# Six of eight transposes of h move from TensorE and ScalarE to DMA transposes issued by SyncE

### What does this kernel compute?

```python
def fp4_quant_dequant(x):          # blocks of 16 along the last dim
    scale = max(max|block| / 6, 1e-12)
    return _GRID[searchsorted(_MID, |x / scale|)] * sign(x) * scale

def fp4_linear(x, w):
    return einsum('bsk,nk->bsn', fp4_quant_dequant(x), fp4_quant_dequant(w))

# x [16, 512, 256], ctx [16, 64, 256], w_gate and w_up [704, 256], w_down [256, 704]
x = x + softmax(layernorm(x) @ ctx.T) @ ctx
z = layernorm(x)
h = silu(fp4_linear(z, w_gate)) * fp4_linear(z, w_up)
x = x + fp4_linear(h, w_down)
```

### What was edited?

For tiles 0 to 5, SyncE issues one DMA transpose of the whole 128 x 1408 float16 buffer `h_hl[n % 2]` into `hT[n % 2]`, once both halves are written and, from tile 2 on, once `down(n - 2)` has released `hT`. PE's transposes and ACT's copies of these tiles are gone; tiles 6 and 7 keep them. `down(n)` waits for the landing (`hT_loaded[n]`). DVE's writes of `h_hl` for tile n, from n = 2 on, wait for the landing of transpose n - 2, where they waited for PE's transposes. The stores of the first three pairs are put between and behind the transposes in SyncE's order. The wait of PE's first transpose of h for the saved weights goes to `down(0)` as well.

```diff
--- before.py
+++ after.py
@@ -67,6 +67,7 @@
     chunks_of = [(b - a, ZB) for a, b in GU] + [(1, HB)] * KC
     FIRST_CHUNKS = GU[0][1] // 2
     GU_BLOCKS, ALL_BLOCKS = CH * ZB, sum(blocks_of)
+    BY_DMA = 6
 
     with ExitStack() as stack:
         def sb(name, shape, dtype=F32):
@@ -206,6 +207,7 @@
         h_mag_ready, h_grid_ready = sem("h_mag_ready"), sem("h_grid_ready")
         h_sum_ready = sem("h_sum_ready")
         h_hi_ready, h_lo_ready, hT_ready, hT_saved = sem("h_hi_ready"), sem("h_lo_ready"), sem("hT_ready"), sem("hT_saved")
+        hT_loaded = [sem(f"hT_loaded{n}") for n in range(BY_DMA)]
         down_ready = sem("down_ready")
 
         block = stack.enter_context(nc.Block())
@@ -352,10 +354,27 @@
             load_xT(3)
 
 
-            for q in range(PAIRS - 1):
+            def transpose_h(n):
+                sp.wait_ge(h_hi_ready, n + 1)
+                sp.wait_ge(h_lo_ready, n + 1)
+                if n >= 2:
+                    sp.wait_ge(down_ready, n - 1)
+                sp.dma_start_transpose(out=hT[n % 2][:], in_=h_hl[n % 2][:].rearrange("p h f -> p (h f)")).then_inc(hT_loaded[n], 16)
+
+            def store_rows(q):
                 for t in range(PAIR):
                     sp.wait_ge(rows_ready[PAIR * q + t], 1)
                 sp.dma_start(out[q], x1[q][:]).then_inc(rows_stored, 16)
+
+            transpose_h(0)
+            transpose_h(1)
+            transpose_h(2)
+            transpose_h(3)
+            transpose_h(4)
+            store_rows(0)
+            transpose_h(5)
+            store_rows(1)
+            store_rows(2)
             for t in range(PAIR):
                 sp.wait_ge(rows_ready[PAIR * (PAIRS - 1) + t], 1)
                 sp.dma_start(out[PAIRS - 1][:, t, :], x1[PAIRS - 1][:, t, :]).then_inc(rows_stored, 16)
@@ -590,7 +609,7 @@
                 act.activation(h_mag_view(), h[n % 2][:], ACT.Abs, scale=ROUNDER).then_inc(h_mag_ready, 1)
 
             def save_hT(n, part):
-                act.wait_ge(hT_ready, 2 * n + part + 1)
+                act.wait_ge(hT_ready, 2 * (n - BY_DMA) + part + 1)
                 if n >= 2:
                     act.wait_ge(down_ready, n - 1)
                 chunks = hT_chunks(part)
@@ -692,30 +711,18 @@
             z_magnitude(3)
             silu_of_gate(4, 0)
             silu_of_gate(4, 1)
-            save_hT(0, 0)
-            save_hT(0, 1)
             h_magnitude(3)
-            save_hT(1, 0)
-            save_hT(1, 1)
             save_zT(3)
             silu_of_gate(5, 0)
             silu_of_gate(5, 1)
             silu_of_gate(6, 0)
             h_magnitude(4)
-            save_hT(2, 0)
-            save_hT(2, 1)
             silu_of_gate(6, 1)
             h_magnitude(5)
             silu_of_gate(7, 0)
             silu_of_gate(7, 1)
-            save_hT(3, 0)
-            save_hT(3, 1)
-            save_hT(4, 0)
             h_magnitude(6)
-            save_hT(4, 1)
-            save_hT(5, 0)
             h_magnitude(7)
-            save_hT(5, 1)
             save_hT(6, 0)
             save_hT(6, 1)
             save_hT(7, 0)
@@ -983,7 +990,7 @@
                 dve.wait_ge(h_grid_ready, n + 1)
                 dve.wait_ge((h_scale_hi_ready, h_scale_lo_ready)[hl], n + 1)
                 if n >= 2:
-                    dve.wait_ge(hT_ready, 2 * (n - 1))
+                    dve.wait_ge(hT_loaded[n - 2], 16)
                 dve.tensor_tensor(rows_of_pairs(h_hl[n % 2][:, hl, :], 1), rows_of_pairs(h_grid[n % 2][:], 1),
                                   over_pairs((h_scale_hi, h_scale_lo)[hl][:, n], 1),
                                   ALU.mult).then_inc((h_hi_ready, h_lo_ready)[hl], 1)
@@ -1346,10 +1353,10 @@
 
             def transpose_h(n, part):
                 pe.wait_ge(h_lo_ready if part else h_hi_ready, n + 1)
-                if n == 0:
+                if n == BY_DMA:
                     pe.wait_ge(wT_saved, GU_B + DN_B)
                 else:
-                    pe.wait_ge(hT_saved, 2 * (n - 1) + part + 1)
+                    pe.wait_ge(hT_saved, 2 * (n - 1 - BY_DMA) + part + 1)
                 for m, ch in enumerate(hT_chunks(part)):
                     last = pe.transpose(hT_bank(part)[:, m * P:(m + 1) * P],
                                         h_hl[n % 2][:].rearrange("p h f -> p (h f)")[:, ch * P:(ch + 1) * P], ident16[:])
@@ -1358,10 +1365,14 @@
             def down(n):
                 if n == 0:
                     pe.wait_ge(zT_saved, PAIRS)
+                    pe.wait_ge(wT_saved, GU_B + DN_B)
                 else:
                     pe.wait_ge(rows_ready[n - 1], 1)
                 for part in range(2):
-                    pe.wait_ge(hT_saved, 2 * n + part + 1)
+                    if n < BY_DMA:
+                        pe.wait_ge(hT_loaded[n], 16)
+                    else:
+                        pe.wait_ge(hT_saved, 2 * (n - BY_DMA) + part + 1)
                     for ch in hT_chunks(part):
                         last = pe.matmul(down_view(n), hT[n % 2][:, ch, :], wd[:, ch, :], start=(ch == 0), stop=(ch == HC - 1))
                         if ch < LC:
@@ -1415,16 +1426,10 @@
             gate_and_up(4, 0)
             gate_and_up(4, 1)
             gate_and_up(4, 2)
-            transpose_h(0, 0)
-            transpose_h(0, 1)
-            transpose_h(1, 0)
             gate_and_up(5, 0)
             gate_and_up(5, 1)
-            transpose_h(1, 1)
             transpose_z(3)
             gate_and_up(5, 2)
-            transpose_h(2, 0)
-            transpose_h(2, 1)
             down(0)
             gate_and_up(6, 0)
             gate_and_up(6, 1)
@@ -1433,15 +1438,9 @@
             gate_and_up(7, 0)
             gate_and_up(7, 1)
             gate_and_up(7, 2)
-            transpose_h(3, 0)
-            transpose_h(3, 1)
             down(2)
-            transpose_h(4, 0)
-            transpose_h(4, 1)
-            transpose_h(5, 0)
             down(3)
             down(4)
-            transpose_h(5, 1)
             transpose_h(6, 0)
             down(5)
             transpose_h(6, 1)
```

### What did one profiled run look like?

One profiled execution on the slowest core, in us unless ns is written; L12 is line 12 of the kernel. 1 busy time (PEld: TensorE's weight loads), 2 busy tenths in 40 slices (PEclk: granted clock), 3 DMA queues, 4 the chain that ended last, 5 costly groups with the idle time before them and its releaser, 6 DMA issues.

```text
span 108.2 us, 1809 instructions; the slowest of 8 cores (106.1 to 108.2 us)
## 1 busy us (share of the span) xinstructions
PE 85.2 (79%) x552; PEld 56.1 (52%) x552; DVE 90.4 (84%) x229; ACT 67.1 (62%) x143; POOL 42.8 (40%) x69
## 2 busy tenths in 40 slices
PE   0054469639989979979797969799999997799980
PEld 0053349326867953434545444448656477576650
DVE  0435699999999999559999999999999999798901
ACT  4007499579899889345779756967266172754230
POOL 6053249647870510640360493930165705710000
PEclk9999999999999999999999999999999999999999
DMA  3799995000000000000000000000000200020211
GB/s 84 176 304 294 281 330 202 0 0 3 3 0 0 0 6 0 0 0 0 0 0 0 6 3 3 0 0 6 0 0 0 97 0 0 6 97 0 97 48 48
DMA packets 2968, 5.67 MB, mean 52 GB/s; under 512 B 336, under 2 KB 720, under 8 KB 2960
## 3 DMA queue, kind: packets, MB, share of 16 engines
q1 hardware_dynamic: 2960, 5.57, 16.6%
HBM read 4.52 MB, written 1.05 MB: 51 GB/s over the span
## 4 chain that ended last, share of the span: by engine, by line
PE 63%; DVE 14%; ACT 8%; issue 6%; DMA 5%; SPq 1%; DVEq 0%; ACTq 0%
PE gu_ps L1343 23%; PE down_ps L1366 10%; PE down_ps L1369 6%; PE mag_ps L1260 6%; PE mag_ps L1241 5%; DMA ctxT<-ctxT_dram 5%; PE hT_ps L1295 4%; PE hT_ps L1354 3%; DVE h L919 3%; PE gu_ps L1229 2%; ACT hT L597 2%; ACT silu L581 2%; DVE x L995 1%; PE mag_ps L1251 1%; PE down_ps L1324 1%
## 5 line engine op out<-in xcount | busy, mean ns | idle before, releaser
L1343 PE MATMUL gu_ps<-wgu,zT 128*128 128x512 f16 (+1 forms) x144 | 32.5, 381 | 3.7 <-DVE h L919 2.8
L1343 PEld LDWEIGHTS gu_ps<-wgu,zT 128*128 128x128 f16 x144 | 14.0, 101 | 19.7 <-issue 5.1
L406 POOL TENSOR_TENSOR h<-h,h_inv 128x704 f32<-128x704 f32 x7 | 11.0, 1565 | 20.4 <-DVE h_inv L933 20.4
L1366 PE MATMUL down_ps<-wd,hT 128*128 128x256 f16 x88 | 16.7, 274 | 1.2 <-DVE x L995 0.8
L597 ACT ACTIVATE hT<-hT_ps 128x640 f16<-128x640 f16 (+1 forms) x16 | 11.5, 754 | 6.4 <-PE hT_ps L1354 6.1
L581 ACT ACTIVATE silu<-gu_ps,gu_exp 128x256 f32<-128x256 f32 (+1 forms) x16 | 8.6, 554 | 10.1 <-PE gu_ps L1343 10.0
L393 POOL TENSOR_TENSOR w_v<-w_v,w_inv 128x1024 f32<-128x1024 f32 (+2 forms) x5 | 9.9, 1980 | 6.7 <-DVE w_inv L764 6.7
L1369 PE MATMUL down_ps<-wd,hT 128*128 128x256 f16 (+1 forms) x48 | 11.4, 274 | 0.0
L741 DVE TENSOR_REDUCE w_scale<-w_v 128x32 f32<-128x512 f32 (+3 forms) x6 | 5.5, 913 | 6.8 <-DMA w_v<-w_gu_dram 6.8
L387 POOL TENSOR_TENSOR ln_rstd<-ln_vareps,minus_half 128x2 f32<-128x2 f32 x8 | 5.9, 740 | 11.2 <-DVE ln_vareps L729 11.2
L1366 PEld LDWEIGHTS down_ps<-wd,hT 128*128 128x128 f16 x88 | 7.9, 98 | 3.7 <-DVE x L995 1.8
(11 more groups left out here) (117 smaller groups left out, 175.2 us busy)
## 6 DMA issues: line engine op xcount, KB each, us to landing
x_in<-x_dram SPq DMA_DIRECT2D x4, 256.0 KB, 9.2
xT_in<-xT_dram SPq DMA_DIRECT2D x4, 256.0 KB, 9.6
out_dram<-x SPq DMA_DIRECT2D x3, 256.0 KB, 2.2
w_v<-w_dn_dram SPq DMA_DIRECT2D x2, 352.0 KB, 9.2
w_v<-w_gu_dram SPq DMA_DIRECT2D x2, 256.0 KB, 3.3
w_v<-w_gu_dram SPq DMA_DIRECT2D x1, 512.0 KB, 6.6
w_v<-w_gu_dram SPq DMA_DIRECT2D x1, 384.0 KB, 7.9
out_dram<-x SPq DMA_DIRECT2D x2, 128.0 KB, 1.9
```

The costliest lines, as they stand in the source:

```text
L406: pool.tensor_tensor(v, v, over_h_blocks(h_inv[:, n]), ALU.mult).then_inc(h_v_ready[n], 1)
L1343: last = pe.matmul(gu_ps[:, a * P:b * P], zT[q][:, t, zh, c, :], wgu[:, wh, c, a * P:b * P], start=(i == 0), stop=(i == len(steps) - 1))
L1366: last = pe.matmul(down_view(n), hT[n % 2][:, ch, :], wd[:, ch, :], start=(ch == 0), stop=(ch == HC - 1))
```

### How long did it take before?

| | before |
|---|---|
| time, median of 3 (lowest to highest) | 110.48 us (109.73 to 111.24) |
| span of the profiled execution, slowest of 8 cores | 108.2 us (cores 106.1 to 108.2) |
| PE busy | 85.2 us (79%) |
| DVE busy | 90.4 us (84%) |
| ACT busy | 67.1 us (62%) |
| POOL busy | 42.8 us (40%) |
| DVE busy from 76 to 84 us | 7.76 of 8.00 us |
| PE busy from 76 to 84 us | 8.00 of 8.00 us |
| granted TensorE clock, every core | 1.000 |

### What was predicted before the run?

VectorE was taken to bound the kernel. The larger of two shifts, 2L - 6.6 = 3.0 us at L = 4.8 us, less 0.7 us of recovered VectorE idle time, gave +2.3 us: 112.8 us, range 109.2 to 118.5.

### What happened to the run time?

The edit cost 2.9% of the run time.

| | before | after |
|---|---|---|
| time, median of 4 (lowest to highest) | 110.27 us (109.73 to 111.24) | 113.94 us (113.11 to 114.46) |
| ratio, with its 95% interval | | 1.029 (1.024 to 1.034) |
| span of the profiled execution, slowest core | 108.2 us | 111.9 us |
| PE, DVE, ACT busy on that core | 85.2, 90.4, 67.1 us | 83.4, 90.1, 59.4 us |
| granted TensorE clock, by core | 1.000 | 0.969 to 0.985 |

The kernel became slower by 2.9%, about 3.2 us; the medians of all executions, in the first row, lie 3.7 us apart, because the ratio leaves out executions in which one die was over 1% longer than the other at a lower clock, or which lay over 1.5% above the fastest of their kernel. The ratio's interval, 1.024 to 1.034, is 2.6 to 3.8 us.

A forecast was written before the change was run, and what follows sets the result against it.

The forecast's parts named there:

- the first wait: VectorE, before writing tile 5's h_hl, waits for transpose 3 to land: a stall of L - 2.6 us.
- VectorE sets the pace: From 76 to 84 us VectorE is busy 7.76 of 8.00 us, so PE's and ACT's shed work is mostly off the path.
- The 0.7 us credited to the full change: VectorE's idle time before two additions of down's output, 0.55 and 0.26 us, which the change can give back.
- L: Latency of a 352 KB DMA transpose, SBUF to SBUF: estimated 4.8 us, between bounds of 2.2 and 9.2 us.
- a longer chain through transpose 5 and tile 5's addition: Late h_hl of tile 5, transpose 5, down(5), then its addition before tile 7's last rounding: shift 2L - 6.6 us, or 3.0.
- Transpose 5 starts when tile 5's halves are written: In the chain behind tile 5's h_hl, which ended at 93.15 us before, its end starts transpose 5, then down(5).
- The strongest way to the other side: All DMA transposes land like plain stores, 2.5 us; nothing stalls and the time is 109.7 us; chance one in four.

### Why the time came near the forecast, though terms of its sum were off

The forecast was 112.8 us (109.2 to 118.5); the kernel took 113.9, slower by 2.9%, about 3.2 us. The direction and the first wait were right. The main cause was not in the forecast: PE, emptied of transposes, sat idle for 2.8 to 2.9 us, its granted clock fell to 0.50, and that cost about 2.3 us; the stall that was forecast cost the other 0.9. That the sum came near is luck: the landing time in it was too large, and the term for the clock was missing.

- *VectorE sets the pace, so relieving PE and ACT wins little.* This held. With only the first three transposes of h on DMA, and no wait lengthened, the kernel took 110.60 us beside 110.65 of before, ratio 0.9987 (0.9965 to 1.0008), with PE and ACT relieved of 33 transposes and 6 copies. The 0.7 us credited to the full change came nowhere: those idle times of VectorE stood ahead of the additions of tiles 3 and 5, and in the changed kernel they are 1.68 and 0.62 us instead of 0.55 and 0.26.
- *VectorE must wait for transpose 3 before it writes tile 5's half into the same buffer. L being the time from a transpose's issue to its landing, and 2.6 us the time between the end of tile 3's writing and the start of tile 5's, the stall is L - 2.6 us.* The place and the formula were right: the transpose landed in 3.6 us and VectorE sat idle for 1.03 us. With the clock held up by filling work on PE, this stall is what remains: ratio 1.008, or 0.9 us; with a third `h_hl` buffer and a third `hT` buffer besides, 1.0005. With the third `h_hl` buffer alone, on a core whose clock held, VectorE came to tile 7's gate times up after 24.70 us, as before, where it had taken 25.83.
- *L, estimated at 4.8 us, measured 3.6.* This term was mis-sized by 1.2 us. The middle of the two bounds, a plain store of 256 KB at 2.2 us and a load of 352 KB among others at 9.2, leaned too far to the load, which had queued behind others. The forecast took the larger of two shifts, this stall and a longer chain through transpose 5 and tile 5's addition, 2L - 6.6 us. With 3.6 us the chain gives 0.6 us and the stall 1.0: the stall decides, and the sum would have been 110.48 + 1.0 - 0.7 = 110.8 us, inside 2%.
- *Transpose 5 starts when tile 5's halves are written.* This step failed. It also needs the `hT` buffer that tile 3's down product reads: in the changed kernel the halves were written at 95.4 us and the transpose started at 97.11, as soon as that product ended. With the clock held up by filling work it was 91.97 and 92.28 us on the same core. So it was through this wait that the slow product reached transpose 5.
- *What the forecast left out is the main cause: PE's clock.* It took the idle time that PE's shed work leaves to cost nothing. Before, the transposes of tile 4 and the first part of tile 5 stood between the down products of tiles 2 and 3 and left PE idle there for 0.55 us; without them PE was idle for 2.87 us, and then the granted clock was 0.50 for 3.5 us. The down product of tile 3 took 3.7 us in place of 2.2. With 46 useless transposes of the identity put in that gap, and all six transposes of h still on DMA, the changed kernel went from a ratio of 1.029 to 1.008: 2.3 us of the loss of 3.2 (1.5 to 3.1 by the two intervals). The other 0.9 is the stall.
- The Trainium skill's page "TensorE: Matmul & The Clock Gate", in its section "HAM oscillation — how this bites in real kernels", describes a matmul kernel whose PE waits for DMA transfers, drops to half rate, and starts the next group cold. This case's trace agrees, with a clock of 0.50 that begins between 0.5 us before and 0.5 us after the end of the idle time on the eight cores, though PE waited here for a VectorE instruction that had itself been held up.
- *The strongest way to the other side, transposes as fast as plain stores and nothing stalled, 109.7 us.* It did not come. In the changed kernel plain stores of 128 and 256 KB landed in 1.7 and 2.6 us; carried on in a straight line to 352 KB that is an estimate of 3.3 us, and the transpose took 3.6. The page "Advanced Engine Details and Errata" of the Trainium skill says in its section "X-Bar Transpose (TRN2)" that transposes go as fast as regular DMAs, and these rows come near to that; but the forecast's 2.5 us for a plain transfer of this size was too low, and 3.6 us already exceeds the 2.6 us that VectorE left.

The chain, then: 66 transposes and 12 copies left PE and ACT and bought nothing, as VectorE was the limit; transpose 3's 3.6 us held VectorE for 1.0 us; and PE, emptied of work, lost its clock. In the profiled execution that made the path from tile 7's gate times up to the last addition 1.4 to 1.6 us longer on seven cores, where the clock was down for 3.5 us, and 2.3 us longer on core 4, where it was down for 6.9. The time is that of the slowest of eight cores, and in two of the four executions the core with the longest span had a mean clock of 0.970, near core 4's 0.969. That such a core then sets the time is argued from this and was not tested by a run.

What stays open is why the clock fell on one core and not on another: with three `h_hl` buffers, PE's idle time was 1.74 us on core 0 and on core 2 of the same execution, and only core 2 fell. Why it stayed down for 3.5 us on some cores and for 6.9 us on others is open too.

### What carries over to other kernels?

Before moving PE's work elsewhere, see what stands in the gap that it leaves: transposes off the critical path may be what holds the granted clock at full rate for the matmuls behind them. For a DMA in place of an on-chip copy, list every consumer and every writer that its landing releases, and compare its time with the slack of each; here the writer of the source buffer, two tiles later, had 2.6 us and the landing needed 3.6. A third buffer takes that stall away; alone it left the clock falling in eight of ten executions. Where the engine that sets the pace is relieved of nothing, a move gains nothing even when it costs nothing.

### What did the runs show of the hardware?

- A DMA transpose of 128 x 1408 float16 from SBUF to SBUF took 3.5 to 4.9 us from issue to landing on core 2, median 3.6, and each occupied SyncE's queue for about 1.4 us. The six added 8,640 packets for 2.2 MB, about 250 bytes each.
- In the changed kernel PE was idle for 2.83 to 2.87 us on every core, and the granted clock fell to 0.50 on every core: at the earliest 0.5 us before that idle time ended (core 4, 91.1 and 91.59 us), at the latest 0.5 us after it (core 3, 91.5 and 90.99 us). It stayed there for 3.5 us on seven cores and 6.9 us on core 4, though PE was busy again; VectorE's path grew by 1.4 to 1.6 and by 2.3 us.
- With a third `h_hl` buffer that idle time was 1.74 or 1.75 us on all eight cores of the profiled execution. The clock fell on three of them, 0.6, 0.6 and 1.6 us after PE had started again, for 7.0, 7.0 and 3.5 us.
- With an identical program, nine of ten executions with a third `h_hl` buffer ranged from 109.95 to 112.52 us, and the clock of each core told them apart: 1.000 everywhere in the two shortest, lower on one to three cores in the other seven. The tenth, 116.65 us, had all four cores of one die at 0.878 to 0.912.
